# Mamba steps of a decoder kernel: Y products interleaved by token tile with the out products

## The edit

The block of the Y products and the block of the out products of a step become one loop over the four token tiles: the two instructions of an out product, then the eight of the tile's Y products. All waits of both stand ahead of the loop, those of Y first. The two signals stand at the last token tile.

```diff
-        if 0 <= n < STEPS:
-            pe.wait_ge(*L.after("xdt_kept", n + 1))
-            pe.wait_ge(*L.after("weighted", n + 1))
-            if n >= 1:
-                pe.wait_ge(*L.after("hid2_kept", n))
-            for t in range(4):
-                for e in range(2):
-                    for b in range(2):
-                        rows, at = slice(64 * b, 64 * b + 64), (2 * t + e) * S
-                        ins = pe.matmul(m.flat(3 + b)[64 * e:64 * e + 64, t * S:(t + 1) * S], m.xdt[rows, n % 2, at:at + S],
-                                        m.sx[rows, n % 2, at:at + S], start=True, stop=True)
-            ins.then_inc(L.s("yT_ready"), 1)
-        n = s - OUT_LAG
+        y, n = s - 3, s - OUT_LAG
+        if 0 <= y < STEPS:
+            pe.wait_ge(*L.after("xdt_kept", y + 1))
+            pe.wait_ge(*L.after("weighted", y + 1))
+            if y >= 1:
+                pe.wait_ge(*L.after("hid2_kept", y))
         if 0 <= n < STEPS:
             c, g = n % CT, n // CT
             pe.wait_ge(*L.after("wo_scaled", n + 1))
             pe.wait_ge(*L.after("hid4_kept", n + 1))
             if c == 0 and g:
                 pe.wait_ge(*L.after("out_raw", g))
-            for t in range(4):
-                ins = pe.matmul(m.flat(6 + t // 2)[:, (t % 2) * D:(t % 2 + 1) * D], of_tile(m.h4[:, n % 4, :], t),
+        for t in range(4):
+            if 0 <= n < STEPS:
+                out = pe.matmul(m.flat(6 + t // 2)[:, (t % 2) * D:(t % 2 + 1) * D], of_tile(m.h4[:, n % 4, :], t),
                                 m.wos[:, n % 2, :], start=(c == 0 and t % 2 == 0), stop=(c == CT - 1), skip_group_check=True)
-            ins.then_inc(L.s("out_added"), 1)
+                if t == 3:
+                    out.then_inc(L.s("out_added"), 1)
+            if 0 <= y < STEPS:
+                for e in range(2):
+                    for b in range(2):
+                        rows, at = slice(64 * b, 64 * b + 64), (2 * t + e) * S
+                        ins = pe.matmul(m.flat(3 + b)[64 * e:64 * e + 64, t * S:(t + 1) * S], m.xdt[rows, y % 2, at:at + S],
+                                        m.sx[rows, y % 2, at:at + S], start=True, stop=True)
+                if t == 3:
+                    ins.then_inc(L.s("yT_ready"), 1)
```

## The program it belongs to

```python
proj = hidden_states @ in_proj_w            # gate, x, B, C, dt
hbc = silu(causal_conv4(hbc) + conv_b)      # x, B, C after the convolution
scores = einsum('bcihn,bcjhn->bcijh', C, B) * decay * dt
Y = einsum('bcijh,bcjhp->bcihp', scores, x)
yh = Y + D_param * x
hidden = yh * silu(gate)
hidden = hidden * rsqrt(mean(hidden**2) + eps) * norm_w
return hidden @ out_proj_w                  # 4096 -> 256
```

## Baseline

| what | before |
|---|---|
| time, median of 3 runs | 4281.36 us (4277.6 to 4282.62) |
| the profiled execution, its own time | 4280.5 us |
| its span in the profile | 4278.5 us |
| mean granted TensorE clock over the span | 0.812 of full speed |
| TensorE matmuls busy | 3256.7 us (76%) |
| VectorE busy | 2533.6 us (59%) |
| first and last start of a Y product (L1934) | 1747.0 and 2553.0 us |
| chain that ended last, share of out products (L1945) | 6% |
| the same, G (L1907) and X (L1902) products | 5% and 5% |
| the same, Y products (L1934) and transposes (L1915) | 2% and 1% |

### One profiled run, no edit

How to read it: one execution, slowest core, us unless ns; L and a number is a source line. 1 busy time by engine, 2 the same in 40 slices (tenths; PEclk the granted TensorE clock), 3 DMA queues, 4 the chain that set the end, 5 groups by cost and what they waited for, 6 DMA issues and landing times.

```text
span 4278.5 us, 58156 instructions
## 1 busy us (share of the span) xinstructions
PE 3256.7 (76%) x21320; PEld 2207.3 (52%) x21320; DVE 2533.6 (59%) x4773; ACT 1150.8 (27%) x2207; POOL 703.4 (16%) x666
## 2 busy tenths in 40 slices
PE   6864567777565668999999997897897889766763
PEld 4543467666344554566666653434435457544542
DVE  3347832023878673899999983455553246688323
ACT  2213310100222232566666651111111112233110
POOL 1120001011000000455555540000000000000012
PEclk8876755578777786999999998798898989876776
DMA  1000010400000001333333312000000000000122
GB/s 39 0 0 11 7 53 20 132 22 6 0 0 0 10 12 47 110 105 104 104 103 104 104 54 73 1 1 1 0 1 16 0 0 0 19 8 15 40 85 74
DMA packets 107797, 158.43 MB, mean 37 GB/s; under 512 B 23813, under 2 KB 62282, under 8 KB 106954
## 3 DMA queue, kind: packets, MB, share of 16 engines
q1 hardware_dynamic: 104714, 148.20, 11.6%
q0 software_dynamic: 2944, 8.39, 0.6%
HBM read 145.52 MB, written 11.01 MB: 37 GB/s over the span
## 4 chain that ended last, share of the span: by engine, by line
PE 51%; issue 30%; DVE 11%; POOL 3%; DMA 2%; ACT 2%; SPq 0%; DVEq 0%; POOLq 0%; ACTq 0%
PE banks L1945 6%; PE banks L2297 6%; PE banks L1907 5%; PE banks L1902 5%; PE banks L1308 3%; PE banks L2306 3%; PE banks L1276 3%; PE banks L1520 2%; PE banks L1293 2%; PE banks L1934 2%; PE banks L369 2%; PE banks L1915 1%; PE banks L2332 1%; DVE work L403 1%; POOL work L201 1%
## 5 line engine op out<-in xcount | busy, mean ns | idle before, releaser
L201 POOL TENSOR_TENSOR work<-work,mhalf 128x1 f32<-128x1 f32 x160 | 89.3, 585 | 2162.8 <-DVE work L229 2162.8
L2039 DVE SCALAR_TENSOR_TENSOR work<-banks,weights,work 128x496 f32<-128x496 f32 (+2 forms) x408 | 298.2, 733 | 70.5 <-ACT work L1998 45.6
L425 PE MATMUL banks<-ident,work 128*128 128x128 f32 x640 | 115.5, 362 | 196.6 <-DVE work L967 111.2
L1945 PE MATMUL banks<-work 128*128 128x256 f32 x1024 | 255.1, 392 | 1.0 <-DVE work L2127 1.0
L2297 PE MATMUL banks<-work 128*96 128x512 f32 x512 | 241.5, 616 | 4.7 <-ACT work L2508 4.7
L1907 PE MATMUL banks<-work,weights 128*128 128x512 f32 x512 | 242.3, 596 | 3.0 <-ACT work L2003 3.0
L1902 PE MATMUL banks<-work,weights 128*128 128x512 f32 x512 | 242.3, 596 | 0.0
L2427 DVE TENSOR_TENSOR work<-banks,weights 96x512 f32<-96x512 f32 x256 | 158.6, 678 | 125.7 <-PE banks L2297 125.2
L2181 POOL TENSOR_TENSOR work<-work 128x512 f32<-128x512 f32 x128 | 165.7, 1295 | 306.6 <-PE banks L1934 301.5
L425 PEld LDWEIGHTS banks<-ident,work 128*128 128x128 f32 x640 | 108.5, 194 | 208.1 <-DVE work L967 115.5
L211 DVE TENSOR_TENSOR work<-banks,work 128x256 f32<-128x256 f32 x112 | 47.6, 425 | 257.8 <-PE banks L1308 109.3
(11 more groups left out here) (379 smaller groups left out, 6735.6 us busy)
## 6 DMA issues: line engine op xcount, KB each, us to landing
weights<-in_mamba_in SPq DMA_DIRECT2D x128, 258.5 KB, 2.7
work<-decay_rows SPq DMA_DIRECT2D x256, 128.0 KB, 3.0
weights<-in_mamba_out SPq DMA_DIRECT2D x128, 129.0 KB, 2.1
weights<-in_moe_w1v SPq DMA_DIRECT2D x16, 768.0 KB, 6.8
weights<-in_moe_w SPq DMA_DIRECT2D x16, 384.0 KB, 7.6
weights<-in_moe_w SPq DMA_DIRECT2D x16, 352.0 KB, 3.5
x<-in_x SPq DMA_DIRECT2D x1, 2048.0 KB, 8.7
work<-in_ctx SPq DMA_DIRECT2D x32, 64.0 KB, 1.9
```

The source lines that it names most:

```text
L425: ins = pe.transpose(m.bank(j, u // 4)[:, (u % 4) * P:(u % 4 + 1) * P], m.pr[:, j, u * P:(u + 1) * P], m.ident[:])
L1945: ins = pe.matmul(m.flat(6 + t // 2)[:, (t % 2) * D:(t % 2 + 1) * D], of_tile(m.h4[:, n % 4, :], t), m.wos[:, n % 2, :], start=(c == 0 and ...
L2039: ins = dve.scalar_tensor_tensor(y3[:, :, shift:S], x3[:, :, 0:S - shift], tap[:, 3 - shift:4 - shift], y3[:, :, shift:S], ALU.mult, ALU.add)
```

## Forecast, written ahead of the run

TensorE was taken as the bound; three more handovers (+0.33 us) less 0.06 us from out made +0.27 us a step, times 128 steps +35 us, so 4316 us, range 4262 to 4355 us.

## Timing with the edit

Run time went up by 3.5%.

| | before | after |
|---|---|---|
| median of 4 runs each | 4281.99 us | 4432.22 us |
| range | 4277.6 to 4283.95 us | 4429.49 to 4432.91 us |
| span of the profiled execution | 4278.5 us | 4427.8 us |
| VectorE busy over the span | 2533.6 us | 2446.1 us |

The changed kernel is slower by 150 us: the ratio is 1.0351, with a 95% interval of 1.0333 to 1.0369. The forecast was 4316 us.

The account below looks back on a forecast made before the run.

Parts of the forecast that it names:

- What bounds the stretch: In the steady steps TensorE is the bound, busy 100.00 of 100 us at clock 1.00, with VectorE at 92.83 us.
- The cause: In each step, the handover from quadrants to the full array comes four times instead of once.
- The price of a trip: Three more handovers a step at 0.05 to 0.14 us, likeliest 0.11, make +0.33 us.
- From full array to quarters: Where Y follows out: the 134 ns load hides behind a 256-column matmul of 0.21 us and costs nothing.
- From quarters to full array: Behind Y: its 0.19 us over streaming is out's full weight load, 189 ns, hidden only by a 64-column matmul (0.05 us).
- may lose half: The out block may lose half of its 0.11 us over streaming, counted as 0.06 us less a step.
- No new wait should form: Y ends about 1.8 us later, but VectorE still has 3.97 us of X, G and transposes before the next out.
- The other side: Y's 0.19 us is quadrant loads, which out matmuls then hide: 0.15 us a step goes, 4262 us; chance of faster 0.23.

## Afterwards

### Why the prediction was wrong

The change put the Y products (64x64 weights, four quarters of the TensorE array at once) and the out products (128x128 weights) of a Mamba step in alternation, by token tile. It made the kernel slower by 150 us, from 4282.0 to 4432.2 us, and the forecast was slower by 35 us, in a range that ended at 4355 us. The direction and the kind of cause were right; the price was three times too small.

**What bounds the stretch: right.** TensorE was forecast to be the bound, so that a longer step of its own instructions is a longer kernel. It is busy 100.00 of 100 us at granted clock 1.00 before and after, and the steady step grew from 6.42 to 7.49 us in its own instructions.

**The cause: right.** The forecast named the handover between quarters and full array, three more of them in a step. This is the main cause: with four round trips in a step for one, the steady step grew by 1.07 us, and over 124 such steps this is 133 of the 150 us. With out and Y interleaved by two token tiles instead of one the step was 6.78 us and the kernel 1.44% slower than before; with one, two and four trips the step is 6.42, 6.78 and 7.49 us, 0.36 us for each more. With Y replaced by half as many products of the same 64 columns on the full array, in the same alternation, the step was 7.39 us, equal to that of the same products in one block. With the order alone turned, out in one block and then Y, it was 6.42 us as before. So it is the change of tile size, and neither the alternation, nor the short matmuls, nor the later end of Y.

**The price of a trip: the step that failed.** The forecast put "three more handovers at 0.05 to 0.14 us, likeliest 0.11". A trip costs 0.36 us. Even at the highest of those prices three handovers make 0.42 us a step, or 54 us in 128 steps. The trip has three parts, of which the forecast priced one, took a second for nothing and a third for a gain:

- From full array to quarters it said that the small load is "hidden behind a 256-column matmul (0.21 us against a 134 ns load), so it costs nothing". It costs 0.09 us: the small load is not hidden, it starts 0.09 us after the last full-array columns have streamed. The evidence stood in the rows of before: the transposes took 0.53 us with Y behind them for 0.43 us of streaming. The forecast listed this excess of 0.10 us and then gave it to no cause.
- From quarters to full array it took the 0.19 us by which Y exceeds its streaming for the out load, and then priced a new handover at a likeliest 0.11 us, by taking the load to be hidden in part by the last Y matmul. Measured are 0.17 us a trip, and the out load is not in them: it starts only when they are over, together with its matmul, and nothing is pulled ahead.
- The first full-array matmul behind Y takes 0.10 us more (0.48 us for 0.38 us, stamped for one out instruction): this is its own load, unhidden. Before, this was the 0.11 us excess of the out block, of which the forecast said that out "may lose half": the sign was wrong, since the excess belongs to the trip and came four times. The size fits: 16 short full-array matmuls back to back, each with a full load, took 0.108 us each.

All three excesses of the old step (0.10, 0.19 and 0.11 us) belonged to one trip, 0.40 us as read off then and 0.36 us by the rows of after. Taken together and multiplied by three they would have given about +1.2 us a step, and some +150 us.

The Trainium skill, page "TensorE: Matmul & The Clock Gate", section "LDWEIGHTS (loading the stationary operand)", puts the ns of a weight load at its number of columns divided by 1.2. For 128 columns that is an estimate of 107 ns; the 0.108 us of the short full-array matmuls agree. The same page, "Step-by-step: what each phase is for", says that TensorE pulls a load ahead of matmuls in flight where the row groups do not conflict or where it goes to the background weight buffer. The traces agree between products of one tile size (before, X's load is stamped 0.21 us ahead of its matmul, behind out) and show it at none of the changes of size looked at, in either direction.

**"No new wait should form": right in the steady step, wrong at the end.** With only the order turned, the out block first and then Y, the step stayed at 6.42 us and the kernel took 4286.5 us, 5 us over before. But the last four steps have no X and G products to cover VectorE's work; out then waits up to 1.86 us on it, and the stretch at the end is 18.4 us longer. The waits are 5.4 us of this (6.4 for 1.0 us). Three of the four steps have both Y and out and so nine more trips, by estimate 3.2 us at 0.36 us each. The other 9.8 us are, by the same estimate, the clock: it fell behind a wait of 1.57 us and was 0.56 over these steps for 1.00, and at the lower level an out pair behind Y took 1.15 us for 0.63 us. With the order alone turned the waits were 6.9 us and the clock fell too, but was back at 1.00 after some 4 us; no run shows why it stayed low in the changed kernel.

**The other side:** the forecast gave 0.23 to a gain, from the small loads being hidden by out. It was not seen. Loads of 64x64 weights behind a 256-column matmul start 0.09 us after its columns have streamed.

### What to carry to other kernels

Count the changes of tile size on a bound TensorE, not the instructions. In this float32 kernel a trip from 128x128 weights to 64x64 ones and back cost 0.36 us at full clock, as much as 430 columns of streaming (other tile sizes and types were not run), so products on quarters belong in one block, and the blocks should be few. To price a new order, add all excesses over streaming around the old place of a block, behind it and ahead of it, and give each a cause before multiplying; an excess left without one is the term that will be missing. One trip a step was still worth its price here: with Y replaced by half as many products on the full array, which do not even keep heads and sequences apart, the step was 7.39 us for 6.42 us.

### What the runs showed of the hardware that was not expected

VectorE's clamp of the decay (float32, 128x512, in place, one input) took 1.49 us in the median before and 0.42 us after, the same instruction on the same buffers. The source view of that line, minimum, median and maximum in ns, before:

```profile
L2087 DVE TENSOR_SCALAR work<-work x128: 415/1492/1537, 1726.1 to 2525.3; 128x512 f32<-128x512 f32 x128
```

and after:

```profile
L2090 DVE TENSOR_SCALAR work<-work x128: 414/418/1498, 1721.8 to 2650.1; 128x512 f32<-128x512 f32 x128
```

The timelines show what stood beside it. Before, it ran under GpSimd's multiply:

```profile
2106.41 1.27 POOL L2181 TENSOR_TENSOR work<-work 128x512 f32<-128x512 f32 x1 [2.74 <-PE banks L1934]
2106.46 1.50 DVE L2087 TENSOR_SCALAR work<-work 128x512 f32<-128x512 f32 x1
```

After, GpSimd was idle, since it waited on the later Y:

```profile
2101.61 0.42 DVE L2090 TENSOR_SCALAR work<-work 128x512 f32<-128x512 f32 x1
...
2104.36 1.27 POOL L2184 TENSOR_TENSOR work<-work 128x512 f32<-128x512 f32 x1 [3.54 <-PE banks L1947]
```

1.50 us is about GpSimd's remaining 1.22 us and then 0.42 us, less 0.14 us: the two took turns. This agrees with the Trainium skill, page "SBUF — State Buffer", section "Who interferes with whom", which has VectorE in some modes and GpSimd take a shared port pair in turns, for a whole instruction. No run here changed only that, so the cause is read from the timelines and not shown by an experiment. For the time it was without effect: with the order alone turned, VectorE's clamp took 0.42 us in the median too, and the kernel was no faster. At the same step of 6.42 us that kernel has VectorE busy 83.0 us between 2100 and 2200 us, for 92.8 us before: the shift of one engine's place in the step had freed some 10 us in 100 where VectorE was not the bound. (In the changed kernel it is 67.6 us, but there fewer steps fall into the window.)
